# The Hadamard transform ahead of the FFN: DVE butterflies and a transpose straight into the operand, for half of the token rows

### What is the reference?

```python
def fwht(x):                       # normalized Walsh-Hadamard transform over the last dimension
    h = 1
    while h < n:
        x = x.reshape(-1, n // (2 * h), 2, h)
        a, b = (x[:, :, 0, :], x[:, :, 1, :])
        x = jnp.stack([a + b, a - b], axis=2).reshape(-1, n)
        h *= 2
    return (x / jnp.sqrt(n)).reshape(orig_shape)

def ffn(input):
    x = fwht(x * SU_ug) / SCALE        # n = 512
    x_up = x @ W_up.T * (Wscale_ug[:INTER] * SCALE)      # INTER = 2048
    x_gate = x @ W_gate.T * (Wscale_ug[INTER:] * SCALE)
    x = jax.nn.silu(x_gate) * x_up
    x = fwht(x * SU_dp) / SCALE
    return x @ W_down.T * (Wscale_dp * SCALE)

h = tok(x)                             # embedding, RMS norm, projection; x: (16, 256) ids below 128
h = h + attn(layernorm(h))             # 16 heads of 32, squared scores, causal, normalized by their sum
h = h + ffn(layernorm(h))
```

### What does the change do?

For blocks 2 to 7 and token rows 0 and 1, DVE makes all nine levels of the 512-point transform, by turns between `wide` and `x_mid`, in f32. Each level is two instructions of 256 elements per partition. The DMA transpose of the split row then writes `xT` directly, both parts. PE's two mix matmuls, ACT's copy of the bank and DVE's subtraction are gone for these rows. Rows 2 and 3, and all rows of blocks 0 and 1, stay as they were. The counts of the semaphores `xhada_ready`, `xThi_done` and `xT_done` go by `mixes`, and PE waits at slot 0 for the landing of the second transpose as well.

```diff
--- before.py
+++ after.py
@@ -84,6 +84,14 @@
 
 def later(n, slots):
     return slots if by_matmul(n) else tuple(s + 1 for s in slots)
+
+
+def whole(n, m):
+    return not by_matmul(n) and m < 2
+
+
+def mixes(n, m):
+    return 4 * n + m if by_matmul(n) else 2 * n + 2 + m
 
 
 def first(n):
@@ -251,7 +259,7 @@
         tab_stored idp_land pg_land0 pg_land1 pg_land2 pg_land3 pg_land4 pt_land0 pt_land1 pt_land2 pt_land3 pt_land4 ps_done
         onehotT_ready onehot_ready count_ready count_copied picked p_done ph_done pl_done
         heads_ready den_done rden_done vl_copied o_summed o_done oh_done ol_done o_flipped oT_done
-        wo_ready h1_done bn_done mv_done ve_done rstd_done xs_done xa_done xm_done xh_done xl_done
+        wo_ready h1_done bn_done mv_done ve_done rstd_done xs_done xa_done xw_done xm_done xh_done xl_done
         flip_ready xc_done xhada_ready xThi_done xT_done
         gate_ready up_ready silu_done a_done ah_done al_done y_ready y_done y_last_done""".split()
         S = {n: sem(n) for n in names}
@@ -397,7 +405,13 @@
 
             def x_turn(n, m):
                 sp.wait_ge(S["xl_done"], 4 * n + m + 1)
-                sp.wait_ge(S["xhada_ready"], 4 * n + m)
+                if whole(n, m):
+                    if m == 0:
+                        sp.wait_ge(S["up_ready"], FT * n)
+                    nc.sync.dma_start_transpose(xT[:, :, :, m * P:(m + 1) * P].rearrange("p l k t -> p (l k) t"),
+                                                x16.rearrange("p l d -> p (l d)")).then_inc(S["xn_land"], 16)
+                    return
+                sp.wait_ge(S["xhada_ready"], mixes(n, m))
                 nc.sync.dma_start_transpose(xn16.rearrange("p (k t) -> p k t", t=P),
                                             x16.rearrange("p l d -> p (l d)")).then_inc(S["xn_land"], 16)
 
@@ -893,7 +907,7 @@
                                 way, g = fetched(n, s // 4, m)
                                 dve.wait_ge(S[f"pt_land{way}"], 16 * g + 16)
                         if s == 1:
-                            dve.wait_ge(S["xhada_ready"], 4 * n)
+                            dve.wait_ge(S["xhada_ready"], mixes(n, 2))
                         dve.wait_ge(S["pl_done"], i - 1)
                         nc.vector.tensor_tensor(prod[:, s % 2, :], halves_of[:, 0, s % 4, :], halves_of[:, 1, s % 4, :], ALU.add)\
                             .then_inc(S["ps_done"], 1)
@@ -952,7 +966,7 @@
                                                ALU.mult, ALU.subtract).then_inc(S["xl_done"], 1)
 
             def xT_low(n, m):
-                dve.wait_ge(S["xThi_done"], 4 * n + m + 1)
+                dve.wait_ge(S["xThi_done"], mixes(n, m) + 1)
                 c = slice(m * P, (m + 1) * P)
                 nc.vector.tensor_tensor(xT[:, 1, :, c], PICK[1][:, :].rearrange("p (k t) -> p k t", t=P), xT[:, 0, :, c],
                                         ALU.subtract).then_inc(S["xT_done"], 1)
@@ -985,9 +999,18 @@
                 nc.vector.tensor_scalar(ve[:, m:m + 1], mv[:, 1:2], 1e-5, None, ALU.add).then_inc(S["ve_done"], 1)
                 dve.wait_ge(S["xl_done"], i)
                 dve.wait_ge(S["ol_done"], QUADS * n + QUADS)
-                nc.vector.scalar_tensor_tensor(wide[:, :], row, mv[:, 0:1], su_b[:, :], ALU.subtract, ALU.mult)\
-                    .then_inc(S["xs_done"], 1)
+                nc.vector.scalar_tensor_tensor(x_mid if whole(n, m) else wide[:, :], row, mv[:, 0:1], su_b[:, :],
+                                               ALU.subtract, ALU.mult).then_inc(S["xs_done"], 1)
                 dve.wait_ge(S["xs_done"], i + 1)
+                if whole(n, m):
+                    butterfly(halves(wide[:, :], 1), halves(x_mid, 1)).then_inc(S["xa_done"], 1)
+                    dve.wait_ge(S["xa_done"], i + 1)
+                    for k in range(1, 8):
+                        to, come = (wide[:, :], x_mid) if k % 2 == 0 else (x_mid, wide[:, :])
+                        butterfly(halves(to, 1 << k), halves(come, 1 << k)).then_inc(S["xw_done"], 1)
+                        dve.wait_ge(S["xw_done"], 14 * (n - 2) + 7 * m + k)
+                    butterfly(halves(wide[:, :], 2 * P), halves(x_mid, 2 * P)).then_inc(S["xm_done"], 1)
+                    return
                 butterfly(halves(x_mid, P), halves(wide[:, :], P)).then_inc(S["xa_done"], 1)
                 dve.wait_ge(S["xa_done"], i + 1)
                 butterfly(halves(wide[:, :], 2 * P), halves(x_mid, 2 * P)).then_inc(S["xm_done"], 1)
@@ -998,7 +1021,7 @@
                 low_at, mix_at, wo_at = later(n, X_LOW_AT), later(n, X_MIX_AT), later(n, WO_AT)
                 if s in low_at:
                     x_low(n, low_at.index(s))
-                if s in mix_at:
+                if s in mix_at and not whole(n, mix_at.index(s)):
                     xT_low(n, mix_at.index(s))
                 if s in wo_at:
                     row_sum(n, wo_at.index(s))
@@ -1290,8 +1313,8 @@
                 copy(o16[:, 0, :], wide[:, :]).then_inc(S["oh_done"], 1)
 
             def xT_high(n, m):
-                act.wait_ge(S["xhada_ready"], 4 * n + m + 1)
-                if m == 0:
+                act.wait_ge(S["xhada_ready"], mixes(n, m) + 1)
+                if m == 0 or m == 2 and not by_matmul(n):
                     act.wait_ge(S["up_ready"], FT * n)
                 copy(xT[:, 0, :, m * P:(m + 1) * P], PICK[1][:, :].rearrange("p (k t) -> p k t", t=P))\
                     .then_inc(S["xThi_done"], 1)
@@ -1652,7 +1675,7 @@
                     pe.wait_ge(S["xc_done"], m + 1)
                 else:
                     pe.wait_ge(S["xn_land"], 16 * (4 * (n - 1) + m + 1))
-                pe.wait_ge(S["xT_done"], 4 * n + m)
+                pe.wait_ge(S["xT_done"], mixes(n, m))
                 if first(n) and m == 0:
                     pe.wait_ge(S["hada16_ready"], 1)
                 if n == 1 and m == 0:
@@ -1725,7 +1748,9 @@
                 if s < FT:
                     i = FT * b + s
                     if s == 0:
-                        pe.wait_ge(S["xT_done"], 4 * b + 4)
+                        pe.wait_ge(S["xT_done"], mixes(b, 4))
+                        if b > 1:
+                            pe.wait_ge(S["xn_land"], 16 * (4 * b - 2))
                         pe.wait_ge(S["y_done"], 3 * b - 2)
                     if s >= 2:
                         pe.wait_ge(S["a_done"], i - 1)
```

### What does the profiler show before the change?

The page is one execution under the profiler, slowest core; times in us unless marked ns, Lnnn a source line. Parts: engine busy times, 40 slices in busy tenths (PEclk is TensorE's granted clock), DMA queues, the critical chain, the costliest instruction groups (busy, mean ns, idle before and its releaser), DMA issues.

```text
span 1304.6 us, 18006 instructions
## 1 busy us (share of the span) xinstructions
PE 1226.0 (94%) x6718; PEld 584.9 (45%) x6718; DVE 660.7 (51%) x1252; ACT 436.0 (33%) x828; POOL 574.7 (44%) x492
## 2 busy tenths in 40 slices
PE   7865879889999999999999999999999999999998
PEld 4552334334444444444444444444444444444444
DVE  2589599555564545544644545454554454451110
ACT  4874665521243023411432134302341143212210
POOL 1462487411575237531764166523753176311210
PEclk9987889999999999999999999999999999999999
DMA  9810144543452344333443345234433343120000
GB/s 322 309 33 1 33 73 87 107 97 65 113 106 59 95 104 106 65 81 90 109 93 73 87 107 106 51 96 104 106 65 81 93 109 82 33 73 9 1 1 32
DMA packets 230904, 112.86 MB, mean 87 GB/s; under 512 B 209400, under 2 KB 210736, under 8 KB 230320
## 3 DMA queue, kind: packets, MB, share of 16 engines
q1 hardware_dynamic: 219632, 77.52, 26.6%
q0 software_dynamic: 10240, 33.56, 9.3%
q10 hardware_dynamic: 960, 0.75, 0.2%
HBM read 52.82 MB, written 9.70 MB: 48 GB/s over the span
## 4 chain that ended last, share of the span: by engine, by line
PE 77%; DVE 9%; POOL 5%; ACT 4%; issue 3%; DMA 2%; SPq 0%; ACTq 0%; DVEq 0%; POOLq 0%
PE bank L1434 24%; PE bank L1435 24%; PE bank L1436 24%; DMA att<-ids_b 1%; POOL p L529 1%; PE bank L1610 1%; DVE wd L689 1%; POOL h_row L556 1%; POOL hid L580 1%; DVE a L1036 1%; PE bank L1429 1%; DVE h L677 1%; ACT sg L1147 1%; PE bank L1660 1%; PE bank L1499 1%
## 5 line engine op out<-in xcount | busy, mean ns | idle before, releaser
L1434 PE MATMUL bank<-xT,wgu 128*128 128x512 f16 x1024 | 391.4, 382 | 4.7 <-DVE a L1036 2.8
L1435 PE MATMUL bank<-xT,wgu 128*128 128x512 f16 x1024 | 391.3, 382 | 0.0
L1436 PE MATMUL bank<-xT,wgu 128*128 128x512 f16 x1024 | 391.0, 382 | 0.0
L580 POOL TENSOR_TENSOR hid<-a,hid 128x512 f16<-128x512 f32 x128 | 174.4, 1362 | 171.5 <-ACT hid L1150 171.3
L1036 DVE SCALAR_TENSOR_TENSOR a<-bank,kap,sg 128x512 f32<-128x512 f32 x128 | 96.0, 750 | 299.5 <-PE bank L1436 225.3
L1434 PE MATMUL bank<-wd,hid 128*128 128x512 f16 x512 | 195.2, 381 | 0.0
L1436 PE MATMUL bank<-wd,hid 128*128 128x512 f16 x512 | 195.1, 381 | 0.0
L1435 PE MATMUL bank<-wd,hid 128*128 128x512 f16 x512 | 195.1, 381 | 0.0
L1434 PEld LDWEIGHTS bank<-xT,wgu 128*128 128x128 f16 x1024 | 101.1, 99 | 125.1 <-issue 6.3
L1436 PEld LDWEIGHTS bank<-xT,wgu 128*128 128x128 f16 x1024 | 100.8, 98 | 123.0 <-issue 3.8
L1435 PEld LDWEIGHTS bank<-xT,wgu 128*128 128x128 f16 x1024 | 100.7, 98 | 118.7 <-issue 2.8
(11 more groups left out here) (223 smaller groups left out, 1470.0 us busy)
## 6 DMA issues: line engine op xcount, KB each, us to landing
out<-a SPq DMA_DIRECT2D x24, 256.0 KB
wgu<-in_L_ffn_W_gate SPq DMA_DIRECT2D x4, 1024.0 KB, 14.8
wgu<-in_L_ffn_W_up SPq DMA_DIRECT2D x4, 1024.0 KB, 15.0
wd<-in_L_ffn_W_down SPq DMA_DIRECT2D x4, 1024.0 KB, 15.8
out<-h_row SPq DMA_DIRECT2D x8, 256.0 KB
hid<-att_table,ids_p POOLq DMA_INDIRECT x72, 3.6
xT<-in_L_tok_proj_weight SPq DMA_DIRECT2D x1, 1024.0 KB, 8.6
p<-in_L_attn_Wq SPq DMA_DIRECT2D x1, 1024.0 KB, 12.0
```

Source lines behind the costliest of these rows:

```text
L580: nc.gpsimd.tensor_tensor(hid[:, 1, s, :], a32[:, :], hid[:, 0, s, :], ALU.subtract)\
L1434: mm(dst, w[0], v[0], start=first, stop=False)
L1435: mm(dst, w[0], v[1], start=False, stop=False)
L1436: return mm(dst, w[1], v[0], start=False, stop=final)
```

### How long did it take before?

| | |
|---|---|
| median of 3 runs | 1306.54 us (1305.65 to 1308.63) |
| profiled execution | 1306.45 us, span 1304.6 us |
| busy over the span | PE 1226.0 us (94%), DVE 660.7 (51%), ACT 436.0 (33%), POOL 574.7 (44%) |
| 600 to 750 us, busy | PE 149.22 of 150 us, DVE 75.69, ACT 42.11, POOL 69.16, granted clock 1.00 |
| chain that ended last | PE 77%, DVE 9%, POOL 5%, ACT 4%, issue 3%, DMA 2% |

### What was expected?

PE was taken to bound the steady loop; its 0.86 us saved per block would be eaten by waiting for late transposes, moving each of six blocks out by 1.4 us, 8.4 us in all, to 1315 us, range 1309.5 to 1323.

### Faster or slower?

The edit cost 0.54% of the run time.

The changed kernel takes 1313.80 us (median of 10 runs, 1312.61 to 1322.41) against 1307.31 us for the kernel before in the same session (10 runs). The ratio is 1.0054, 95% interval 1.0037 to 1.0071: slower by half a per cent, 6.5 us by the medians. The profiled executions, of 1315.68 us and 1306.45 us, have spans of 1313.8 us and 1304.6 us. All ratios here are taken over the executions and not from the medians; two executions behind the ratios of the experiments, of over 1840 us at a granted clock of 0.65, are left out of them.

A forecast was written before the change was run, and what follows sets the result against it.

The forecast's parts named there:

- The price of a level: On DVE, a level takes 0.80 us from one pair to the next, so 14 levels are 11.2 us per block.
- The fear that small distances would cost more: On DVE, butterflies with small strides may cost more than the 0.42 us of the wide ones, stretching the range upward.
- What DVE's idle time takes up: Between first row sum and last split, 8.6 us of DVE idle time absorbs some of 9.8 us added work.
- The last transpose: Behind row 2's store on SyncE, it moves from 746.6 to about 748.6 us and lands near 751.8 to 752.1.
- The sum: The block boundary moves out by 1.2 to 1.6 us; six blocks times 1.4 us is 8.4 us.
- PE's saving without waits: Four mix matmuls fewer on PE save 0.86 us per block, 5.2 us in all; the kernel would end at 1301.3 us.

### Why was the prediction right?

The prediction of 1315 us, range 1309.5 to 1323, was that the four matmuls saved on PE in each of six blocks would be lost to waits for the last rows' transposes, because DVE's added work makes those rows late. (A mix is PE's product of a transposed row with the 128x128 Hadamard matrix; after the change only rows 2 and 3 have one.) The kernel took 1313.80 us against 1307.31 us before, 0.5% more (ratio 1.0054, interval 1.0037 to 1.0071), and the traces show this mechanism. The forecast change was 8.4 us; the medians show 6.5 us, the loop in the traces 7.8 us.

**The main cause.** DVE runs in order, and seven more levels for each of two rows, 14 times 0.80 us per block, stand ahead of the splits of rows 2 and 3. Their transposes land after PE has come to the two mixes left: PE loses 0.98 and 1.50 us there in a traced block (0.94 to 1.14 and 1.28 to 1.50 us over the six), and saves 0.86 us of matmuls and an old gap of 0.28 us. That leaves +1.34 us, and the block grew by 1.35 us. With the seven levels left out, and the direct transposes kept, the kernel took 1299.72 us (ratio to the kernel before 0.9946): the waits at the mixes of the six blocks went. So the direct transpose into the operand costs nothing that can be seen.

**The price of a level.** It was put at 0.80 us, from the two upper levels of the kernel before; the levels at distance 1 to 64 are just as fast. In the trace after, the add of a level takes 424 to 427 ns and its subtraction 417 to 421 ns, at every distance, and a level starts 0.80 us behind the last one. The fear that small distances would cost more was unfounded. The Trainium skill, page "VectorE: DVE Perf Modes", section "The TRN2 errata — SBUF-src ops pay a fixed extra latency per instruction", states (N+151)/0.96 ns for an f32 add of two tensors. An estimate by that page for 256 elements is 424 ns, and the adds of this trace agree. By the same formula 157 ns of that do not grow with the elements; the trace points the same way, as an f32 multiplication of two tensors of 512 elements took 0.69 us and not 0.85.

**What DVE's idle time takes up.** The last split was to come about 2 us later: 9.8 us of net work on DVE and 0.72 us of waiting for ACT's scaling, against 8.6 us of idle time. The idle time in the traced block was 8.77 us. The 2.5 us taken for each of the two subtractions is a mean over all four of a block; the two that went had 2.71 and 2.24 us ahead of them, so the mean happened to fit. From the first row sum to the last split the trace has 31.54 us before (713.16 to 744.70) and 33.46 after (717.17 to 750.63): 1.92 us later. This step stands. So does its other side: with row 0 alone on DVE the idle time suffices, and the kernel is faster than before, 1304.58 us (ratio 0.9974, interval 0.9956 to 0.9991).

**The last transpose.** It was to issue 2.0 us later, behind the store of row 2, and to land after 3.15 us, near 751.8 to 752.1 us on the clock of the trace before. It issued 1.92 us later, counted from the first row sum, and PE's mix started 3.35 us behind the issue (752.54 to 755.89), which is 751.88 us on the old clock. The order on SyncE matters as the prediction said: the store waits for DVE's output row, which runs behind the last split. With the transpose put ahead of the store the kernel took 1306.80 us, 7.0 us less than the changed one by the medians of two sessions (8.1 us less in the loop of the traces).

**The sum.** 1.2 to 1.6 us per block were predicted, 1.35 us measured; six such blocks would give 8.1 us, and the traces have 7.8 from the first to the last block-ending row. One term was missing. PE's saving without waits was taken as 0.86 us per block, so the time of a kernel in which DVE is early enough as 1301.3 us. In the kernel before, PE also loses 0.28 us per block because the mix of row 2 waits for row 1's subtraction, and the change takes that away too. Without the levels the loop is 6.9 us shorter and not 5.2. The rows for it stood in the trace of before, as a start that came 0.50 us behind the last one instead of 0.22, in a place with no bracket. It did not change the predicted time, since the last transpose's landing sets the end of the block whatever PE's saving is.

**An expectation that missed.** Adding the seven levels for rows 0 and 1 to the kernel before, with its mixes kept, was put at 14 to 18 us over that kernel. It took 1334.67 us, 26.8 us more. The engine in order was thought through for the splits only: the subtraction of row 0 is also on DVE, behind row 2's chain, and the next mix needs it. PE stood 3.13 us there in each of six blocks. In three of them it lost some 1.6 us more to a lower clock, in the other three 1.2 us at the next mix. In the changed kernel both subtractions of rows 0 and 1 are gone, and so is this trap.

### What carries over to other kernels?

Work that is moved from the busiest engine to one with idle time is free only up to the idle time between the first and the last instruction of the chain that it lengthens, not up to the engine's idle share: here DVE was idle half of the time, but only 8.8 us of it per block lay in the chain, and 9.8 us were put there. Do the part that fits (one row instead of two gave 0.3%). Then look at the queue that issues the last transfer: SyncE's store of row 2 waited for a DVE instruction that runs behind the last split, and it stood ahead of the transfer that PE waited for. That place in the queue cost 7 us here. With the order changed, two rows on DVE cost no more than none (ratio 0.9988, interval 0.9973 to 1.0003).

### What did the runs show that was not expected?

With the seven lower levels added on DVE to the kernel before, and PE's mixes kept, PE waited 3.13 us at a mix in each of six blocks. In one of them its starts are 749.53 and 752.88 us. The granted clock was first 1.00 for the next matmuls, then 0.50, that is 1.2 GHz instead of 2.4, between 753.80 and 756.80 us, and 1.00 again from 757.50. The Trainium skill, page "TensorE: Matmul & The Clock Gate", Part 1, tells of a clock gate that follows how busy PE has been and has a half rate of 1.2 GHz; the row of 0.50 agrees.

The clock fell behind three of these six equal waits, and stayed at 1.00 behind the other three. There the faster PE came early to the next mix and waited 1.2 us for it. So the lower clock cost 1.6 to 1.7 us of matmul time where it came, but only 0.4 to 0.5 us of the block's time: from the mix of row 1 to the mix of row 2 it is 7.18 to 7.29 us with it and 6.81 to 6.82 us without.

The same is seen in code that no change touched. At the first mix of block 1 PE waits 2.7 us in all six kernels of this document. Behind it the clock fell in the profiled executions of the changed kernel and of the one with the levels added to the kernel before, and stayed at 1.00 in the other four. Windows behind that wait, the changed kernel and the kernel before:

```profile
303.50:305.50 2.00, 2.00 (x6) 0.69 (x5) 0.00 (x0) 0.00 (x0) 0.00 (x0) 0.50 0.29 98
```

```profile
304.90:306.90 2.00, 2.00 (x11) 0.94 (x10) 0.00 (x0) 0.00 (x0) 0.00 (x0) 1.00 1.14 136
```

With what followed it cost the changed kernel's profiled execution 2.5 us. It does not belong to the change, since the kernel with the last transpose ahead of the store runs the same code there and takes 14.10 us where this execution took 16.59. What decides whether the clock falls behind such a wait is not shown by these runs. Behind the twelve shorter waits of the changed loop, 0.94 to 1.50 us, the matmuls keep their distance of 0.22 us, and the granted clock from 330 to 1190 us is 1.00.
